# A graph attention kernel: the products with the values in one row of 64 at every eighth score tile, and another split of the copies

**Trace summary.** The page is one execution under the profiler, slowest core; times in us unless marked ns, Lnnn a source line. Parts: engine busy times, 40 slices in busy tenths (PEclk is TensorE's granted clock), DMA queues, the critical chain, the costliest instruction groups (busy, mean ns, idle before and its releaser), DMA issues. The chain is left out here.

```text
span 3648.9 us, 86814 instructions
## 1 busy us (share of the span) xinstructions
PE 3611.1 (99%) x31685; PEld 2865.9 (79%) x31685; DVE 3151.8 (86%) x5865; ACT 2926.4 (80%) x5373; POOL 802.1 (22%) x406
## 2 busy tenths in 40 slices
PE   8999999999999999999899999999999999999999
PEld 7887777777777777777788877777777777777779
DVE  7665999999999999999766679999999999999986
ACT  3224999999999999999422279999999999999982
POOL 2223445353526262710222100000000000000007
PEclk9999999999999999999999999999999999999999
DMA  7765535353535343434588644444343434343429
GB/s 259 272 241 192 152 94 153 89 152 92 154 96 146 105 143 105 139 107 126 191 322 321 256 151 134 130 121 137 112 138 109 139 111 135 106 138 108 136 86 338
DMA packets 338629, 568.98 MB, mean 156 GB/s; under 512 B 60448, under 2 KB 244512, under 8 KB 338208
## 3 DMA queue, kind: packets, MB, share of 16 engines
q1 hardware_dynamic: 324768, 517.74, 45.1%
q0 software_dynamic: 13440, 45.62, 3.8%
HBM read 386.21 MB, written 176.94 MB: 154 GB/s over the span
## 5 line engine op out<-in xcount | busy, mean ns | idle before, releaser
L928 DVE CUSTOM_DVE_ANT_0 rows_attend<-s_ps_attend,bias_shared 128x1024 f32<-128x1024 f32 x1536 | 1841.9, 1218 | 54.6 <-PE s_ps_attend L1012 5.7
L887 ACT ACTIVATE rows_attend<-rows_attend,neg_max_attend 128x1024 f32<-128x1024 f32 x1536 | 1786.2, 1163 | 2.1 <-DVE neg_max_attend L928 2.1
L1025 PEld LDWEIGHTS t_ps_attend<-ident_shared,rows_attend 128*128 128x128 f32 x12288 | 1403.4, 141 | 324.1 <-ACT rows_attend L887 162.6
L1025 PE MATMUL t_ps_attend<-ident_shared,rows_attend 128*128 128x128 f32 x12288 | 1616.3, 274 | 4.0 <-ACT rows_attend L887 2.0
L771 ACT COPY probs_attend<-t_ps_attend 128x512 f32<-128x512 f32 x1920 | 1119.5, 583 | 125.1 <-PE t_ps_attend L1025 124.2
L1012 PE MATMUL s_ps_attend<-k_st_shared,q_st_shared 128*128 128x512 f32 x3072 | 1089.0, 435 | 5.9 <-PEq L205 3.2
L771 DVE COPY probs_attend<-t_ps_attend 128x512 f32<-128x512 f32 x1152 | 792.0, 688 | 134.2 <-PE t_ps_attend L1025 133.7
L1039 PE MATMUL o_ps_attend<-probs_attend,v_attend 128*32 128x256 f32 x12288 | 742.2, 382 | 1.8 <-DVE probs_attend L771 1.8
L1039 PEld LDWEIGHTS o_ps_attend<-probs_attend,v_attend 128*32 128x32 f32 x12288 | 360.9, 109 | 336.3 <-issue 138.8
L1012 PEld LDWEIGHTS s_ps_attend<-k_st_shared,q_st_shared 128*128 128x128 f32 x3072 | 464.3, 191 | 8.6 <-issue 6.8
L639 PE MATMUL unit_ps_project<-h_t_project,w_parts_project 128*128 128x512 f32 x1728 | 429.3, 398 | 0.0
(11 more groups left out here) (64 smaller groups left out, 1394.4 us busy)
## 6 DMA issues: line engine op xcount, KB each, us to landing
q_st_shared<-q_parts SPq DMA_DIRECT2D x768, 128.0 KB, 3.1
k_st_shared<-k_parts SPq DMA_DIRECT2D x768, 128.0 KB, 2.7
bias_shared<-in_adj SPq DMA_DIRECT2D x128, 512.0 KB, 6.5
q_parts<-bias_shared SPq DMA_DIRECT2D x24, 1024.0 KB, 4.1
k_parts<-bias_shared SPq DMA_DIRECT2D x24, 1024.0 KB, 4.7
v_attend<-v_rows SPq DMA_DIRECT2D x48, 512.0 KB, 3.7
attended_t<-out_t_attend SPq DMA_DIRECT2D x192, 128.0 KB, 1.7
q_parts<-k_st_shared SPq DMA_DIRECT2D x24, 1024.0 KB, 4.3
```

The lines of the kernel that those rows point to most:

```text
L887: nc.scalar.activation(rows[:, n % 4], rows[:, n % 4], ACT.Exp, bias=neg_max[:, n // TILES % 2, t:t + 1], scale=-1.0, accum_out=row_sums[: ...
L928: nc.vector.tensor_tensor_reduce(out=rows[:, n % 4], in0=s_ps[:, n % 2], in1=shared.bias_of(layer, b)[:, q], scale=-1.0, scalar=BIG, op0=A ...
L1025: last = nc.tensor.transpose(t_ps[:, (2 * n + half) % T_BANKS, k * P:(k + 1) * P], rows[:, n % 4, half * HALF + k * P:half * HALF + (k + 1 ...
```

**Starting point.**

| | before |
|---|---|
| median of 3 runs | 3650.11 us (3649.51 to 3653.19) |
| the profiled execution | 3650.65 us, its span 3648.9 us |
| busy: TensorE matmuls, VectorE, ScalarE | 99%, 86%, 80% |
| granted TensorE clock, mean | 0.998 |
| from 400 to 1600 us: exponentials (one for each score tile) | 652, so 1.84 us a tile and 14.72 us a chunk |
| from 400 to 1600 us: mean of an exponential, a copy by ScalarE, a copy by VectorE | 1162, 583, 688 ns |

**Computes.**

```python
h = jnp.maximum(_layernorm(x), 0.0)
# layer 0, for each graph and head
scores = q @ k.T / sqrt(32) + beta * adj
scores = where(adj > 0, scores, -9e15)
probs = softmax(scores, axis=-1)
x = x + (probs @ v)                    # heads side by side
h = jnp.maximum(_layernorm(x), 0.0)
# layer 1, for each graph and head
a = softmax(q @ k.T * 384 ** -0.5 + adj, axis=-1)
x = x + (a @ v) @ Wo.T + bo
```

**Patch.** The two lists of the tiles whose halves ScalarE copies get other members; ScalarE copies ten of the sixteen halves of a chunk as before. All 64 products of a chunk are issued at the eighth tile of the next chunk, before that tile is turned.

```diff
-SCALAR_LOWS = (0, 1, 4, 5)
-SCALAR_HIGHS = (1, 2, 3, 5, 6, 7)
+SCALAR_LOWS = (1, 3, 4, 5, 6)
+SCALAR_HIGHS = (0, 1, 2, 6, 7)
 LEAD = 2
 AHEAD = 3
 T_BANKS = 3
-V_BATCH = 4
+V_BATCH = 8
```

**Estimate beforehand.** A cycle through ScalarE and TensorE was to bound the kernel: 0.65 + 0.42 + 0.65 + 3.6 + 1.15 + 9.2 us, given as 15.7 against 14.72 a chunk. Over about 190 chunks that adds 180 us: 3825 us predicted, range 3760 to 3865.

**After the run.** The edit cost 4.9% of the run time.

The changed kernel takes 3828.29 us, median of 3 runs (3826.11 to 3830.34), against 3650.11 us. The ratio is 1.0486, with a 95% interval of 1.0472 to 1.0500: 178 us slower.

A forecast was written before the change was run, and what follows sets the result against it.

The forecast's parts named there:

- TensorE sets the pace before, ScalarE is nearly full: Before the change, TensorE runs scores, products and turn without a gap; ScalarE has 14.1 us of work per 14.72 us chunk.
- The row saves one switch a chunk, 0.15 to 0.3 us: On TensorE, one switch into and out of the products goes from each chunk; with nothing else, 30 to 55 us saved.
- A cycle of 15.7 us over ScalarE and TensorE: From low copy 5 through turn, scores, 3.6 us row and high copy 7 back again: 15.7 us a chunk against 14.72.
- That leg as six exponentials and about five copies: ScalarE's work from high copy 7 to the next low copy 5: exponentials at 1.14 us, copies mostly at 0.47, 9.2 us.
- VectorE's own cycle is shorter, as it has more slack: VectorE's cycle was said to come out shorter than the one through ScalarE and TensorE; no length given.
- The new lists keep ScalarE's ten copies, so they move this little: The changed choice of halves that ScalarE copies was said to have little effect, the count staying ten; no size given.

**Why the prediction was right in its time and cause, and wrong about the lists.**

The main cause: with all 64 products in one row TensorE turns nothing for 3.59 us, ScalarE runs out of halves to copy and waits 1.5 us a chunk in place of 0.63, and the chunk takes 15.66 us in place of 14.72. Over some 190 chunks that is the measured 178 us. With the row of 64 alone and the old lists the kernel took 3877.3 us, 227 us more than before. Below, "low copy 5" is ScalarE's copy of the low half of tile 5, and so on.

- *TensorE sets the pace before, ScalarE is nearly full.* Right. Before, the scores stood 1.34 us apart, or 3.36 us with 32 products, with no gap; ScalarE waited only 0.63 us a chunk.
- *The row saves one switch a chunk, 0.15 to 0.3 us.* Right. By the steps between scores the new order would need 14.46 us without waits, against 14.76. This saving of 0.3 us, or some 55 us in all, is more than eaten up.
- *A cycle of 15.7 us over ScalarE and TensorE: low copy 5, the turn, the scores, the row, the turn, high copy 7, and ScalarE's work back to low copy 5.* Right. Added up from the trace after, it is 15.66 us. (Exponential 6, just ahead of low copy 5 on ScalarE, holds the same turn as well.) The test that tells it from its rivals took the same work from ScalarE at two places. With three quarters of low copy 4 left out, inside the cycle, the kernel took 3794.2 us, 34 less. With three quarters of low copy 6 left out, where ScalarE only gets sooner to its wait, it took 3827.8 us, no less. Neither ScalarE's load as such nor VectorE's waits would give that. Nor does the loss grow evenly with the row: with the new lists a longest row of 32 or 48 products gave the same time (3764.4 and 3764.8 us), one of 64 gave 64 us more.
- *That leg as six exponentials and about five copies.* A miscount: it holds five exponentials and seven copies. Both counts come to 9.2 us (6 × 1.14 + 5 × 0.47, and 5 × 1.14 with seven copies of 0.47 to 0.6), and 9.18 us was measured, so the miscount did no harm by luck.
- *VectorE's own cycle is shorter, as it has more slack.* True, but by 0.18 us only, which the prediction had not worked out. That cycle runs from VectorE's copy of low half 7 over its work of 10.41 us to the `negate` that the scores ahead of the row wait for, then over the scores, the row and the turn: 15.48 us. With low copy 4 shortened, the scores ahead of the row started 0.06 us behind that `negate` in 58 of 78 chunks (in none of 76 in the changed kernel, where the median was 0.26 us), and only 0.18 of 0.33 us came back. When VectorE's product with the divisors was put one tile later, 0.33 us more on that leg, the same cycle came to 15.81 us, and the kernel lost another 28 us (3855.9 us).
- *The new lists keep ScalarE's ten copies, so they move this little.* This step failed. The row of 64 with the old lists took 3877.3 us (one run), so the lists bring 49 us there. The lists with two rows of 32 took 3764.4 us, so there they cost 114 us, 0.6 us a chunk. It is the places of the copies that count, not their number. The larger part, 0.44 us, is TensorE's wait at the turn of tile 1 for low copy 0, which the new lists give to VectorE. The other 0.16 us is ScalarE's: the new lists put high copy 2 and low copy 3 side by side, which leaves ScalarE waiting 1.30 us behind a row at tile 3 and late for the turn of tile 6. The old lists put high copy 7 and low copy 0 side by side, which costs 0.32 us behind the long row. The forecast came out because it added up a cycle that both lists share, and the new lists happen to add no wait to it. That is luck: the same sum for the old lists would have been 52 us short, and outside the range given.

The Trainium skill's page "Perfetto Trace Analysis", section "Identifying the Most-Contended Engine", tells the reader to judge VectorE and ScalarE by occupancy, and to optimize the engine with the highest first. Of these two that is VectorE here (82% of the span, ScalarE 76%). This trace differs: it was ScalarE's work on one leg that set the chunk, and 0.33 us less of it gave 34 us. The next section of that page of the Trainium skill, "Optimization Strategy", says that the same gap repeating on the engine that should be saturated can mean too few SBUF or PSUM buffers for the next tile. The trace fits that so far: the wait of 1.5 us comes once in every chunk, and three banks bound how far ScalarE may lag. No run here shows what more banks would give. By the Trainium skill's page "PSUM — Partial Sum Buffer", section "Specifications (TRN2)", a partition has 8 banks of 512 FP32 values; the kernel's own tiles fill them (four for scores, three for turned halves, one for the output), so a fourth bank for turned halves was not tried.

**What to carry to other kernels.**

Before work of an engine that feeds others is gathered into longer rows, count what its consumers can still have queued when the row begins, given the buffers between them, and compare that with the row: with the old lists 1.86 us of row just fitted here, 3.59 did not. Then add the cycle up from starts in the trace, over both engines; it gave the new period to 0.1 us. Do the same for every other engine that the row holds up: the next cycle was only 0.18 us shorter here, and it capped what a shorter copy could give. An engine's mean load or the number of its copies said little here; where in the order a copy stands, inside the cycle or ahead of the wait, decided whether making it shorter was worth anything.

**What the runs showed that had not been expected.**

- The largest new wait of VectorE, 1.38 us a chunk for the products, cost nothing where it stood: putting the waiting instruction, the product with the divisors, one tile later, behind the copy of low half 7, made the kernel slower, 3855.9 us, since its work then stood in VectorE's own cycle.
- ScalarE's instructions are a little longer in the changed kernel: exponentials take 1173 ns on average and copies 592 ns from 400 to 1600 us, where they took 1162 and 583 ns. In the timeline those during the row take 1.19 and 0.61 us. The same stretch of the other kernels with a row of 64 shows 1173 to 1176 ns for an exponential, that of the kernels whose longest row has 32 or 48 products 1161 to 1164 ns. Why is open.
- A copy of a quarter of the columns (128 of 512) took 277 ns, not a quarter of 592 ns, and the exponential behind it began 0.14 us after the copy did.
